# The three transposes of each weight block placed one by one along TensorE's step, the transpose of the activations moved ahead of the second half of the weighing, two small operations moved to GpSimd

## The diff under test

TensorE's order in a step becomes: scores, weights' transpose of kind 0, transpose of q, `weigh` half 0, transpose of kind 1, transpose of k, turned scores and maxima, transpose of the activations (`turn_hidden`), `weigh` half 1, transpose of kind 2. All three weight transposes of a block now lie in the same step; before, kind 0 lay at the end of the step ahead of it. ScalarE's copies follow the same order, and its copy of the values (`copy_values`) goes to the end of its step, after the exponentials and the copy of the activations. Of `weight_factors`, the inverse `winv` and the factor `wfac` are computed on GpSimd instead of VectorE, ahead of `normalise_weights`. The waits are adapted to the new order.

```diff
--- before.py
+++ after.py
@@ -93,7 +93,7 @@
 W_ROUND = 7
 W_BACK2 = 8
 W_CLAMP = 8
-W_TURN0 = 8
+W_TURN0 = 9
 W_TURN1 = 9
 W_TURN2 = 9
 HALVES = 3
@@ -286,7 +286,8 @@
 
         def turns_until(step):
 
-            return sum(2 * p + lag <= step for p in range(TILES // 2) for _, lag in TURN_ORDER)
+            return sum(2 * p + lag + (kind == 2) <= step for p in range(TILES // 2)
+                       for kind, lag in TURN_ORDER)
 
         def hiddens_until(step):
 
@@ -437,7 +438,7 @@
                 step = n + dict(TURN_ORDER)[kind]
                 pe.wait_ge(wq_ready, i + 1)
                 wait(pe, tw_free, turns_before(i, kind))
-                wait(pe, th_free, hiddens_until(step - 1))
+                wait(pe, th_free, hiddens_until(step if kind == 2 else step - 1))
                 for k in range(NK):
                     mm = nc.tensor.transpose(turnw[:, k * P:(k + 1) * P],
                                              wq[:, kind, k * P:(k + 1) * P], identb[:, :])
@@ -452,10 +453,10 @@
                                              hq[:, n % 2, k * P:(k + 1) * P], identb[:, :])
                 mm.then_inc(th_ready, 1)
 
-            steps([(SCORE, scores), at(W_TURN1, turn_weights, 1), (TURN_Q, turn_q), at(WEIGH, weigh, 0),
-                   at(W_TURN2, turn_weights, 2), (TURN_K, turn_k), (SCORE, turned_scores),
+            steps([(SCORE, scores), at(W_TURN0, turn_weights, 0), (TURN_Q, turn_q), at(WEIGH, weigh, 0),
+                   at(W_TURN1, turn_weights, 1), (TURN_K, turn_k), (SCORE, turned_scores),
                    (SCORE, turn_maxima), (SCORE, mask_turned), (SCORE, subtract_maxima),
-                   at(WEIGH, weigh, 1), at(W_TURN0, turn_weights, 0), (TURN_H, turn_hidden)])
+                   (TURN_H, turn_hidden), at(WEIGH, weigh, 1), at(W_TURN2, turn_weights, 2)])
 
         @block.scalar
         def _(act):
@@ -544,10 +545,10 @@
                 nc.scalar.activation(to, turnw.rearrange("p (k c) -> p k c", k=NK),
                                      ACT.Copy).then_inc(tw_free, 1)
 
-            steps([(HIDDEN, hidden), at(W_TURN1, copy_weights, 1), (TURN_Q, copy_q),
-                   (NORMALISE, normalise), at(W_TURN2, copy_weights, 2), (TURN_K, copy_k),
-                   (WIDEN_H, widen), (COPY_VALS, copy_values), (SCORE, copy_maxima), (SCORE, exponentials),
-                   at(W_TURN0, copy_weights, 0), (TURN_H, copy_hidden)])
+            steps([(HIDDEN, hidden), at(W_TURN0, copy_weights, 0), (TURN_Q, copy_q),
+                   (NORMALISE, normalise), at(W_TURN1, copy_weights, 1), (TURN_K, copy_k),
+                   (WIDEN_H, widen), (SCORE, copy_maxima), (SCORE, exponentials),
+                   (TURN_H, copy_hidden), (COPY_VALS, copy_values), at(W_TURN2, copy_weights, 2)])
 
         @block.gpsimd
         def _(pool):
@@ -626,6 +627,18 @@
                                         inv[:, u, :].bitcast(F32).unsqueeze(2).to_broadcast(
                                             [P, NB, BLOCK]), ALU.mult, saturate=False).then_inc(z_ready, 1)
 
+            def weight_factors(n):
+                if n % 2:
+                    return
+                i = n // 2
+                wait(pool, wy_ready, i * KINDS)
+                pool.wait_ge(ws_steps, i * 4 + 2)
+                nc.gpsimd.tensor_scalar(winv[:, :], wpow[:, :], -1.0, INV_BITS, ALU.mult, ALU.add
+                                        ).then_inc(ws_steps, 1)
+                wait(pool, wq_ready, i - 1)
+                nc.gpsimd.tensor_scalar(wfac[:, i % 2, :], wpow[:, :].bitcast(F32), 16.0, None, ALU.mult
+                                        ).then_inc(ws_steps, 1)
+
             def normalise_weights(n, kind):
                 if n % 2:
                     return
@@ -655,6 +668,7 @@
                                         ALU.subtract).then_inc(wback_steps, 1)
 
             steps([(OUT, add_attention), at(W_BACK2, round_weights_back, 2), (ROUND_H, round_hidden),
+                   (W_FACTORS, weight_factors),
                    at(W_NORM, normalise_weights, 0), at(W_NORM, normalise_weights, 1),
                    at(W_NORM, normalise_weights, 2), (INV_ROOT2, inverse_root2),
                    at(W_ROUND, round_weights, 0), at(W_ROUND, round_weights, 1),
@@ -767,25 +781,20 @@
                     return
                 i = n // 2
                 dve.wait_ge(w_in, (i + 1) * 16 * KINDS)
+                wait(dve, ws_steps, i * 4)
                 nc.vector.tensor_reduce(wamax[:, :],
                                         wraw[:, :, :].rearrange("p k (b j) -> p (k b) j", j=BLOCK),
                                         AX, ALU.max, apply_absolute_value=True
                                         ).then_inc(ws_steps, 1)
 
-            def weight_factors(n):
-                if n % 2:
-                    return
-                i = n // 2
-                wait(dve, wy_ready, i * KINDS)
+            def weight_exponents(n):
+                if n % 2:
+                    return
+                i = n // 2
+                wait(dve, ws_steps, i * 4)
                 dve.wait_ge(ws_steps, i * 4 + 1)
                 nc.vector.tensor_scalar(wpow[:, :], wamax[:, :].bitcast(I32), EXP_FIELD, None,
                                         ALU.bitwise_and).then_inc(ws_steps, 1)
-                dve.wait_ge(ws_steps, i * 4 + 2)
-                nc.vector.tensor_scalar(winv[:, :], wpow[:, :], -1.0, INV_BITS, ALU.mult, ALU.add
-                                        ).then_inc(ws_steps, 1)
-                wait(dve, wq_ready, i - 1)
-                nc.vector.tensor_scalar(wfac[:, i % 2, :], wpow[:, :].bitcast(F32), 16.0, None, ALU.mult
-                                        ).then_inc(ws_steps, 1)
 
             def element_powers(n):
                 if n % 2:
@@ -826,7 +835,7 @@
 
             steps([(OUT, reciprocals), (OUT, weigh_outputs), 
                    (SHIFT2, shifts2), (SCORE, maxima), (SCORE, limit_maxima),
-                   (W_MAXIMA, weight_maxima), (W_FACTORS, weight_factors), (W_CLAMP, clamp_weights), (W_CLAMP, scale_weights),
+                   (W_MAXIMA, weight_maxima), (W_FACTORS, weight_exponents), (W_CLAMP, clamp_weights), (W_CLAMP, scale_weights),
                    (OUT, statistics2), (STATS, statistics), (OUT, mean_and_variance2),
                    (STATS, mean_and_variance), (HIDDEN, hidden_maxima), (SCALE_H, clamp_hidden),
                    (HIDDEN, hidden_powers), (SCALE_H, scale_hidden), (HIDDEN, hidden_factors),
```

## What the kernel has to compute

```python
def _q_w(w):
    return _quantize_mx(w, 2, 1.0, 2.0, 6.0)
def _mx_linear(x, w):
    return jnp.einsum('bsh,oh->bso', _q_act(x), _q_w(w))
...
x = x + _mha(_layernorm(x), ctx, ctx)          # 16 heads of 32, causal, softmax
h = _layernorm(x)
inter = silu(_mx_linear(h, w_gate)) * _mx_linear(h, w_up)   # w_gate, w_up: 2048 x 512
x = x + _mx_linear(inter, w_down)                           # w_down: 512 x 2048
```

## Baseline

| what | value |
|---|---|
| time, median of 3 runs (lowest, highest) | 785.06 us (780.38, 786.54) |
| the profiled execution's own time, and its span | 790.77 us, 788.8 us |
| busy in the stretch 60 to 330 us (270 us): PE, DVE, ACT, POOL | 251.8, 229.1, 168.4, 201.6 us |
| granted TensorE clock in 60 to 150, 150 to 240, 240 to 330, 330 to 420 us | 0.94, 0.87, 0.90, 0.82 |
| granted TensorE clock in 200.16 to 212.42 and in 212.42 to 226.72 us, two steps | 1.00, 0.64 |
| mean of one on POOL: L646 `round_weights`, L654 `round_weights_back`, L617 `add_attention`, L635 `normalise_weights`, L612 `rstd` | 1.17, 1.17, 1.27, 1.39, 0.88 us |
| mean of one on DVE: L806 `weight_magic`, L814 and L824 (clamp and scale of the weights), L686 (half of the maxima), L706 `weigh_outputs`, L701 | 0.96, 0.61, 1.64, 1.22, 0.69, 0.25 us |
| mean of one on DVE: L784 `winv`, L787 `wfac` | 0.65, 0.31 us |

### One profiled run, no edit

The page is one execution under the profiler, slowest core; times in us unless marked ns, Lnnn a source line. Parts: engine busy times, 40 slices in busy tenths (PEclk is TensorE's granted clock), DMA queues, the critical chain, the costliest instruction groups (busy, mean ns, idle before and its releaser), DMA issues. The chain is left out here.

```text
span 788.8 us, 22751 instructions
## 1 busy us (share of the span) xinstructions
PE 718.7 (91%) x8759; PEld 496.6 (63%) x8800; DVE 628.0 (80%) x1425; ACT 533.9 (68%) x886; POOL 444.3 (56%) x456
## 2 busy tenths in 40 slices
PE   1899999999899988989838999999999999999996
PEld 1788888888888877878813444444444444444443
DVE  2566888888978899798685888888888888888886
ACT  2354656657666675666576777777777777777775
POOL 6276777777867778777752444444444444444442
PEclk9899999979989997999858999999999999999999
DMA  5122223321323320221000000000000000000001
GB/s 176 42 81 81 91 91 96 96 67 59 95 69 96 96 88 23 69 69 56 2 0 1 15 27 23 18 29 27 25 18 28 27 27 15 28 28 28 14 28 41
DMA packets 20987, 39.27 MB, mean 50 GB/s; under 512 B 2320, under 2 KB 2448, under 8 KB 20880
## 3 DMA queue, kind: packets, MB, share of 16 engines
q1 hardware_dynamic: 20880, 37.82, 14.8%
HBM read 29.43 MB, written 8.39 MB: 48 GB/s over the span
## 5 line engine op out<-in xcount | busy, mean ns | idle before, releaser
L957 POOL TENSOR_TENSOR fz<-inter,finv 128x512 fp8e4<-128x512 f32 x128 | 151.6, 1185 | 213.6 <-DVE finv L1006 213.6
L939 ACT ACTIVATE fzb<-fz 128x512 bf16<-128x512 fp8e4 x128 | 144.2, 1126 | 0.0
L428 PE MATMUL o_ps<-vals,pT 128*128 128x33 f32 x1024 | 132.0, 286 | 2.9 <-issue 2.8
L428 PEld LDWEIGHTS o_ps<-vals,pT 128*128 128x128 f32 x1024 | 128.5, 204 | 7.6 <-issue 3.9
L971 DVE TENSOR_TENSOR inter<-sg,u_ps 128x512 f32<-128x512 f32 x128 | 88.0, 688 | 56.3 <-ACT sg L926 50.3
L895 PE MATMUL g_ps<-gateT,hT 128*128 128x512 bf16 x497 | 130.0, 381 | 2.3 <-PEq L165 1.3
L913 PE MATMUL y_ps<-downT,iT 128*128 128x512 bf16 x499 | 130.9, 382 | 0.8 <-issue 0.2
L895 PE MATMUL u_ps<-upT,hT 128*128 128x512 bf16 x499 | 130.1, 380 | 0.7
L946 ACT ACTIVATE iT<-t_ps 128x512 bf16<-128x512 bf16 x128 | 76.4, 597 | 77.9 <-PE t_ps L903 77.9
L686 DVE TENSOR_REDUCE nmax<-s_ps 128x8 f32<-128x1024 f32 x64 | 75.3, 1218 | 28.3 <-PE s_ps L381 28.3
L646 POOL TENSOR_TENSOR wy<-wM,wy 128x512 f32<-128x512 bf16 x48 | 54.6, 1166 | 73.0 <-DVE wM L806 73.0
(11 more groups left out here) (89 smaller groups left out, 1222.3 us busy)
## 6 DMA issues: line engine op xcount, KB each, us to landing
x<-x_dram SPq DMA_DIRECT2D x32, 256.0 KB, 2.7
ctx<-ctx_dram SPq DMA_DIRECT2D x32, 256.0 KB, 2.9
out_dram<-y SPq DMA_DIRECT2D x32, 256.0 KB, 2.0
wraw<-w_gate_dram SPq DMA_DIRECT2D x16, 256.0 KB, 3.4
wraw<-w_up_dram SPq DMA_DIRECT2D x16, 256.0 KB, 3.7
wraw<-w_down_dram SPq DMA_DIRECT2D x16, 256.0 KB, 4.4
ident<-identity_dram SPq DMA_DIRECT2D x1, 64.0 KB, 1.9
```

What stands on the lines that cost most here:

```text
L428: mm = nc.tensor.matmul(outputs[:, head // HO, head % HO, :], pT[:, (n * 2 + half) % HALVES, r, g, :], vals[:, u, head, :], start=True, st ...
L939: nc.scalar.activation(blocks_last(zb[:, s, :]), z8[:, c % 3, :].rearrange("p (b j) -> p j b", b=NB), ACT.Copy).then_inc(zb_ready, 1)
L957: nc.gpsimd.tensor_tensor(z8[:, c % 3, :].rearrange("p (b j) -> p b j", b=NB), inter[:, s, :].rearrange("p (b j) -> p b j", b=NB), inv[:, ...
```

## Forecast, written ahead of the run

In the attention phase TensorE set the pace, VectorE close behind. A loop of 24.9 us a pair, 26 or more if the clock drops, against 24.5 before, adds 6 to 24 us in all: 794 us, range 771 to 809.

## On the chip

Change in run time: +9.7%.

The changed kernel takes 858.99 us (median; 857.46 to 863.92) against 784.64 us before, a ratio of 1.0967 (95% interval 1.0904 to 1.103): about 74 us slower. The forecast was 794 us (771 to 809). The way was right, the size far off.

The account below looks back on a forecast made before the run.

Parts of the forecast that it names:

- the pair before: Attention phase before the change: a pair of steps takes some 24.5 us on average, from 26.55 and 22.53 us, sixteen times.
- the fall of the clock: TensorE, after idling 2 to 3 us in one piece: the clock may drop again, bringing the pair to 26 us or more.
- VectorE's work between the scale and the reciprocal: Attention loop, VectorE's other work after clamp and scale, before reciprocal and attention: counted at 2.8 us a pair.
- The last transpose will hold back `weight_magic` and GpSimd's rounding.: End of the step: weight_magic must wait for the last weight transpose; GpSimd's rounding, already waiting 4.4 us a pair, starts later.
- The loop counted as 24.9 us a pair at full clock.: Attention phase, from the end of one last weight transpose to the next, through VectorE, GpSimd and TensorE: 24.9 us.
- TensorE idles 2 to 3 us before the turned scores, for the maxima.: TensorE along the attention loop: 2 to 3 us idle a pair, in one piece before the turned scores.
- ScalarE's later copy of the values gains about 0.3 us a step.: ScalarE in the attention phase: the change removes about 0.3 us of the values' copy ahead of the maxima.
- GpSimd's two operations only lengthen waits.: Attention phase: the two operations taken off VectorE only lengthen VectorE's wait for GpSimd; no gain counted.
- The two gaps of 2 us a pair go away.: TensorE, attention phase: the change removes waits of 1.17 us for scaled weights and 0.78 us for ScalarE to empty the buffer.

Follow-up runs that it names:

- 813: The changed kernel with the weights' three transposes put back to their old places, the rest of the change kept: 813.32 us, ratio 1.0374.

## Looking back

### Why the way was right and the size wrong

**The main cause.** The last of a weight block's three transposes went to the very end of TensorE's step, behind the second weighing, and VectorE's `weight_magic`, which overwrites the same buffer for the next block, waits for it. That closes a loop once per pair of steps: last transpose, `weight_magic`, GpSimd's rounding, VectorE's clamp and scale, VectorE's remaining work, the output of attention, TensorE's next weighing, and on to the next last transpose. Moving the three transposes alone took the kernel from 785.2 to 839.2 us; there `weight_magic` waited 56.9 us in 14 waits for a transpose, and none before. With the whole change a pair took 27.6 us on average, 23.2 before. With all moves kept and only a second buffer for the weights, so that `weight_magic` has no transpose to wait for, the time fell from 859.0 to 810.4 us.

**A second cause, on a queue that the change does not name, hidden behind the first.** ScalarE's copy of the values went to the end of its step. SyncE's load of the next context tile waits for that copy, and the weights' loads stand behind it in the same queue, so they go out later and land late: with that copy moved alone they went out 1.8 us after VectorE's reciprocal of the step, where they had gone out 3.9 us ahead of it. This alone took the kernel from 785.5 to 815.2 us (ratio 1.0352), with 30.7 us of waits of VectorE for the load where there were none. In the changed kernel itself it hardly lengthened the loop: VectorE waited 17.0 us for the load, but in 15 of 16 blocks its clamp of the weights started 0.03 us behind GpSimd's last rounding, for which it had to wait in any case. The late load shows once the loop is cut: it is in the 810.4 us with the second buffer, and with the copy of the values back as well the kernel took 787.6 us, 0.4% above the kernel before, with all other moves in it.

**The rest.** From 839.2 us, with the three transposes alone, to 859.0 us the loop itself grew. From around 190 us on, most pairs took 27.1 us there and 28.1 to 29.6 us in the changed kernel. The rows show TensorE's part, from the first weighing to the end of the last transpose, at 10.9 us there and at 11.4 to 13.1 us here: the transpose of the activations now lies inside it, the last transpose waits 0.55 us until ScalarE has emptied the activations' buffer, and the granted clock differs from pair to pair (0.63 to 0.74 here, 0.69 there). VectorE's part from GpSimd's last rounding to the output of attention is 0.3 us longer. No run separates these.

The forecast's sum had three terms wrong: the pair before, counted at 24.5 us and 23.2 on average; the fall of the clock, allowed for with about 1.1 us and measured at 2.6 and 3.9 us in two pairs; and VectorE's work between the scale and the reciprocal, counted at 2.8 us and measured at 3.85.

Point by point:

- *The last transpose will hold back `weight_magic` and GpSimd's rounding.* Right, and the main cause. GpSimd's wait for `weight_magic` went from 73.0 to 142.9 us over the whole span.
- *A pair takes 24.5 us before.* The base was wrong: that is the mean of two pairs, and the sixteen of the trace were 23.2 us apart on average. Of the 4.5 us that a pair lost, this alone hid 1.3 us, some 20 us in all.
- *The loop counted as 24.9 us a pair at full clock.* Nearly right, 0.8 us too short. Two pairs took 28.34 and 29.60 us; with TensorE's part at the 9.24 us that it took at full clock (in the kernel with a second buffer and the values' copy back) both would be 25.7 us, by estimate. Rounding and the residual took 8.0 us (8.3 counted), reciprocal and attention 1.0 (1.0). Clamp and scale took 2.4 (2.3), but only in sum: the clamp rose from 0.61 to 1.39 us and the scale fell from 1.64 to 0.96. The term that was too small is VectorE's other work between the scale and the reciprocal, 3.85 us instead of 2.8.
- *TensorE idles 2 to 3 us before the turned scores, for the maxima.* The wrong place, and too short. The wait came three operations earlier, before the first weighing: it writes the output buffer that `weigh_outputs` must have read, and TensorE started 0.1 us after that read. The wait was 3.7 and 4.0 us in two pairs of the trace. So the weighing, a weights' transpose and that of k, which I had counted as done by then, came behind the wait. The place as such did not break the count: from the output of attention to the end of the last transpose it had 9.5 us (waits 1.1, maxima 2.4, TensorE 6), and at full clock it is 9.3 us (0.1 and 9.24).
- *After such a gap the clock may drop again and bring the pair to 26 or more.* Right, and this is the term that was most mis-sized in these two pairs. From 205.70 to 209.72 us TensorE did nothing; from 209.72 to 222.39 us the granted clock was 0.63, which is about three quarters of the time at the lower level of 1.2 GHz, and a half weighing took 3.6 us instead of 1.9. That the clock falls after idling and comes back with work is what the Trainium skill says in "TensorE: Matmul & The Clock Gate", Part 1; this trace agrees (0.63 behind the gap, 1.00 in the feed-forward phase from 516 us on, where TensorE is busy for 331 of 340 us). TensorE's stretch behind the wait took 11.88 and 13.12 us instead of 9.24 at full clock, so the clock cost 2.6 and 3.9 us a pair, where the sum allowed about 1.1.
- *ScalarE's later copy of the values gains about 0.3 us a step.* The step that missed the second cause. TensorE's short wait for the maxima's copy did go (6.7 us in 21 waits before), but the count took in ScalarE and TensorE alone, and not the load that waits for the values' copy as well.
- *GpSimd's two operations only lengthen waits.* Not isolated. Together with the moved transposes and the second buffer they come to 0.4%, so no single one of them can be said to cost or gain. In the changed kernel they stand ahead of GpSimd's normalising, which then runs beside VectorE's other work: its exponent operation `powr` (L755) took 1.01 us there instead of 0.17. With the transposes moved alone, that work took 2.7 us and not 3.85.
- *The two gaps of 2 us a pair go away.* Only in part, and nothing was won by it. In 60 to 420 us TensorE waited 8.5 us for the scaled weights before and 5.1 after; for ScalarE to empty the buffer it waited 9.3 us before, and 5.0 after, now ahead of the last transpose. With both causes cut, it waited 19.0 us before weighings, and the time was that of before.

What stays open: why the order with the last transpose right behind that of k took 823 us (one run) rather than 813, and what the move of the activations' transpose or of the two operations does by itself, as part of the 20 us between 839 and 859 us above all.

### What to carry to other kernels

When an operation is moved within an engine's in-order program, list every wait on its semaphore, on all engines and on the queue that issues loads: a late signal holds up not only the instruction that waits for it but all that stand behind that one, here three weight loads behind a context load. For a buffer with one copy, the last reader sets when the next round may begin, so moving a reader to the end of a step can close a loop through several engines; sum that loop from its own rows, with everything that stands behind its first wait on each engine, and price TensorE's part at the clock that it will have behind that wait. Compare the sum with the mean of all repeats before, not with two of them. A second buffer is the test: the time that it gives back is what the loop cost, beyond what other causes then take over.

### What the runs showed of the hardware

A small VectorE operation beside a GpSimd one can take more than twice its time. Three cases, the clamp of the weights with the values' copy moved alone, then clamp and GpSimd's rounding of the activations, and the exponent operation and GpSimd's normalising, in the changed kernel:

```profile
217.32 0.55 DVE L814 TENSOR_SCALAR wM<-wM 128x1536 bf16<-128x1536 bf16 x1
...
231.95 1.04 POOL L625 TENSOR_TENSOR z<-h,inv 128x512 fp8e4<-128x512 f32 x1
232.02 1.39 DVE L823 TENSOR_SCALAR wM<-wM 128x1536 bf16<-128x1536 bf16 x1 [1.10 <-POOL wM L667]
...
234.69 3.13 POOL L648 TENSOR_TENSOR wy<-wraw,winv 128x512 f32<-128x512 f32 x3
236.83 1.01 DVE L755 TENSOR_SCALAR powr<-amax 128x16 int32<-128x16 int32 x1
```

The clamp took 0.55 us where it started ahead of GpSimd's next operation (217.49 us), and 1.39 us where it started 0.07 us behind one that ran until 232.99 us; it ended 0.42 us after that. The exponent operation ended at 237.84 us, GpSimd's three at 237.82 us; one takes 0.17 us in every other step. The Trainium skill, "SBUF — State Buffer", section "Who interferes with whom", says that VectorE in a two-port mode, which a `tensor_scalar` can enter, contends with GpSimd for a pair of ports, and that the one that comes second is blocked until the first is done. That the clamp ended 0.42 us after GpSimd's operation is near to that; in which mode it ran no trace here shows.
